# First steps of a split-float32 graph layer on one core in another order: a tile's statistics ahead of the first full V, the splits of h ahead of chunk 1's, ten warm-up matmuls in place of fourteen

## Chip, cores and metric

The kernel runs on one core of a Trainium2 chip. The metric is the device time of one execution in microseconds (us), as the median of several runs. Nothing is exchanged with other cores; inputs come from HBM and the result goes back there.

## What is computed

The reference, cut to the part that matters (N = 4096 nodes, 256 features, everything in float32):

```python
h = jnp.maximum(_layernorm(x, axis=-1), 0.0)
support = jnp.concatenate((adj @ h, adj, L0_gnn_x), axis=1)
return x + support @ weight + bias      # weight: (256 + 4096 + 256, 256)
```

With the weight cut into w1 (256 rows), w2 (4096 rows) and w3 (256 rows), this is `x + adj @ (h @ w1 + w2) + L0_gnn_x @ w3 + bias`. The kernel calls `V = h @ w1 + w2`; w3 is put behind V as one more block of rows, so that a single long product remains.

## The kernel before, in words

**Tiling.** The 4096 nodes of V are 16 pairs of 128 rows; `s` numbers the pair. The output is made in four passes of 1024 rows, each holding eight or four banks of PSUM. Each pass runs over 17 chunks: one for `L0_gnn_x` against w3 (chunk 0 of a pass) and one for each pair of V. A chunk is 128 x 2048 values, 1 MB, of the transposed adjacency.

**Split operands.** TensorE multiplies values of type float32r. To keep float32 accuracy each operand is split into a high part (ScalarE copies with rounding: `a_high`, L296, into `aH`; `xg_high`, L308; `h_high`, L314, into `hH`; `v_high`, L318; `t_high`, L323) and a low part, the value less its high part (VectorE: `a_low`, L390, into `aL`; `xg_low`, L402; `h_low`, L432, into `hL`; `v_low`, L451; `t_low`, L457). Each product is then three matmuls: high weights on high, low weights on high (L544, L545) and high weights on low (L548).

**Making V, during pass 0.** For each pair s of 256 nodes:
- VectorE takes the statistics of x: `moments` (two BN_STATS, L408), then `centre` (two BN_AGGR, L417, and two subtractions of the mean into `xc`, L423).
- ScalarE takes the deviation (`deviation`, L329), VectorE its reciprocal (`invert`, L428), and GpSimd refines it with six short instructions (`invert_root`, L239 to L247) to `rstd`.
- TensorE transposes xc (`transpose`, four instructions, L632) into `hT`; ScalarE and VectorE split it with the relu applied (`h_high`, `h_low`); TensorE projects it with w1 (`project`, twelve matmuls of 256 columns, L646 to L648) into `vP`.
- VectorE scales by rstd and adds w2 (`v_full`, L445) into `vf`, which `v_high` and `v_low` split into V.
- For six pairs (FAST = 1, 3, 6, 8, 11, 13) GpSimd also makes four combinations of blocks of vf (`combine`, L256 to L261, into `Tf`) for a Strassen-like scheme that passes 1 to 3 use; `t_high` and `t_low` split them into T.

**What sets the order.** The program of every engine is written out by hand in program order, and semaphores tie the engines together; an engine that waits holds all that stands behind it in its list. TensorE's list is: the warm-up matmuls (L654, on the identity, result unused), `transpose(0)`, `project(0)`, half a chunk 0 (`sum_half(0, 0)`), `transpose(1)`, the other half, `project(1)`, and then for each t: `transpose(t+2)`, `sum_half(t+1, 0)`, `project(t+2)`, `sum_half(t+1, 1)`. A `sum_half` is eight high matmuls that wait for aH and four low ones that wait for aL, of 512 columns each. `project(s)` waits for `h_low(s)` (L638). VectorE's list for the first pairs stands at L489 to L510 and then in the loop at L511; ScalarE's stands at L336 to L349 and in the loop at L350. There is one `Tf`, so `combine` waits for the `t_low` of the pair before. The loads are issued by SyncE (L190 to L208): x(s) waits for `centre(s-3)`, w2(s) for `v_full(s-3)`, a chunk for the `a_low` that frees its slot. The two halves of chunk 0 are loaded apart, the first by ScalarE's queue (L283), the second by SyncE's (L194).

From pass 1 on, V and T are complete, and each chunk is only split and multiplied.

Of the kernel before, what the change touches and what calls it, by code (L numbers as in the profile page):

```python
# [9 lines left out]
PAIRS = N // (2 * P)  # L10
# [2 lines left out]
CHUNKS = PASSES * STEPS  # L13
XRING = 3
EPS = 1e-5
WARMUP = 14


A22, A11, A12, A21 = range(4)
# [10 lines left out]
FAST = (1, 3, 6, 8, 11, 13)  # L30
# [15 lines left out]
def first_group(c):  # L46

    return c + sum(fast(d) for d in range(c))
# [12 lines left out]
def build(nc, xn, xt, adj, xg, w1, w2, w3, bias, out):  # L61
# [20 lines left out]
    with ctx:  # L82
# [197 lines left out]
        @block.scalar  # L280
        def _(act):
            act.dma_start(w1raw, w1).then_inc(w1_loaded, 16)
            act.dma_start(raw[:, 0, 0:2], xg[0, :, 0:2]).then_inc(xg_half_loaded, 16)  # L283
            act.wait_ge(eps_ready, 1)
            nc.scalar.activation(warm[:], eps[:], ACT.Sqrt, bias=eps[:]).then_inc(warmed, 1)

            def slot_free(g):
                if before(g) is not None:
                    act.wait_ge(summed, 4 * (before(g) + 1))

            def a_high(c):
                g = first_group(c)
                blocks = 3 if fast(c) else 4
                raw_in(act, c)
                slot_free(g)
                nc.scalar.activation(high_of(g)[:, 0:blocks], raw_of(c)[:, 0:blocks], ACT.Copy).then_inc(aH_ready, 2)  # L296
                if fast(c):
                    act.wait_ge(s_ready, sum(fast(d) for d in range(c)) + 1)
                    slot_free(g + 1)
                    nc.scalar.activation(high_of(g + 1)[:, :], S[:], ACT.Copy).then_inc(aH_ready, 2)  # L300

            def xg_high(half):
                b = slice(2 * half, 2 * half + 2)
                if half == 0:
                    act.wait_ge(xg_half_loaded, 16)
                else:
                    act.wait_ge(raw_loaded[0], 16)
                nc.scalar.activation(aH[:, 0, b], raw[:, 0, b], ACT.Copy).then_inc(aH_ready, 1)  # L308

            def h_high(s):  # L310
                act.wait_ge(hT_ready, s + 1)
                if s >= 2:
                    act.wait_ge(vP_ready, s - 1)
                nc.scalar.activation(hH[:, s % 2], hT[s % 2], ACT.Relu).then_inc(hH_ready, 1)  # L314

            def v_high(s):
                act.wait_ge(vf_ready, s + 1)
                nc.scalar.activation(V[:, :, s, 0, :], vf[:, s % 2], ACT.Copy).then_inc(vH_ready, 1)  # L318

            def t_high(s):  # L320
                n = t_before(s)
                act.wait_ge(tf_ready, n + 1)
                nc.scalar.activation(T[:, n, 0], Tf[:], ACT.Copy).then_inc(tH_ready, 1)  # L323

            def deviation(s):
                act.wait_ge(mv_ready, s + 1)
                if s >= 2:
                    act.wait_ge(r0_ready, s - 1)
                nc.scalar.activation(sd[:, s % 2], mv[:, s % 2, :, 1], ACT.Sqrt, bias=eps[:]).then_inc(sd_ready, 1)  # L329

            def first_sum(p):

                act.wait_ge(summed, 4 * first_group(last_fast(p) + 1))
                nc.scalar.activation(E[:, 0], acc[:, BA], ACT.Copy).then_inc(e0_ready, 1)

            act.wait_ge(w1_loaded, 16)  # L336
            nc.scalar.activation(w1H[:], w1raw, ACT.Copy).then_inc(w1H_ready, 1)
            deviation(0)
            act.wait_ge(w3_loaded, 16)
            nc.scalar.activation(V[:, :, PAIRS, 0, :], w3raw, ACT.Copy).then_inc(w3H_ready, 1)  # L340
            h_high(0)
            xg_high(0)
            v_high(0)
            deviation(1)
            xg_high(1)
            a_high(1)
            h_high(1)
            deviation(2)
            deviation(3)  # L349
            for t in range(PAIRS):  # L350
                if t + 2 < PAIRS:
                    h_high(t + 2)
                if t + 1 < PAIRS:
                    v_high(t + 1)
                    if t + 1 in FAST:
                        t_high(t + 1)
                a_high(t + 2)
                if t + 4 < PAIRS:
                    deviation(t + 4)
            for c in range(PAIRS + 2, CHUNKS):  # L360
                a_high(c)
                if c % STEPS == 0 and pass_of(c) >= 2:
                    first_sum(pass_of(c) - 1)
            first_sum(PASSES - 1)

        @block.vector
        def _(dve):
# [18 lines left out]
            def a_low(c):  # L386
                g = first_group(c)
                blocks = 3 if fast(c) else 4
                dve.wait_ge(aH_ready, 2 * g + 2)
                nc.vector.tensor_tensor(low_of(g)[:, 0:blocks], raw_of(c)[:, 0:blocks],  # L390
                                        high_of(g)[:, 0:blocks].bitcast(f32), ALU.subtract).then_inc(aL_ready, 2)
# [7 lines left out]
            def xg_low(half):  # L399
                b = slice(2 * half, 2 * half + 2)  # L400
                dve.wait_ge(aH_ready, half + 1)
                nc.vector.tensor_tensor(aL[:, 0, b], raw[:, 0, b], aH[:, 0, b].bitcast(f32), ALU.subtract)\  # L402
                    .then_inc(aL_ready, 1)

            def moments(s):
                dve.wait_ge(x_loaded[s % XRING], 16 * (s // XRING + 1))
                for k in range(2):
                    last = nc.vector.bn_stats(bn[:, s % 2, k, :], X[:, s % XRING, k])  # L408
                last.then_inc(bn_ready, 1)
# [16 lines left out]
            def invert(s):  # L426
                dve.wait_ge(sd_ready, s + 1)
                nc.vector.reciprocal(r0[:, s % 2], sd[:, s % 2]).then_inc(r0_ready, 1)  # L428

            def h_low(s):  # L430
                dve.wait_ge(hH_ready, s + 1)
                nc.vector.scalar_tensor_tensor(out=hL[:, s % 2], in0=hT[s % 2], scalar=0.0, in1=hH[:, s % 2].bitcast(f32),  # L432
                                               op0=ALU.max, op1=ALU.subtract).then_inc(hL_ready, 1)

            def v_full(s):
                b = s % 2
                dve.wait_ge(w2_loaded[s % XRING], 16 * (s // XRING + 1))
                dve.wait_ge(vP_ready, s + 1)
                dve.wait_ge(rstd_ready, s + 1)
                if s >= 2:  # L440
                    dve.wait_ge(vL_ready, s - 1)
                if s - 2 in FAST:
                    dve.wait_ge(tf_ready, t_before(s - 1))
                for k in range(2):
                    last = nc.vector.scalar_tensor_tensor(out=vf[:, b, k], in0=vP[b][:, k], scalar=rstd[:, b, k:k + 1],  # L445
                                                          in1=w2s[:, s % XRING, k], op0=ALU.mult, op1=ALU.add)
                last.then_inc(vf_ready, 1)

            def v_low(s):
                dve.wait_ge(vH_ready, s + 1)  # L450
                nc.vector.tensor_tensor(V[:, :, s, 1, :], vf[:, s % 2], V[:, :, s, 0, :].bitcast(f32), ALU.subtract)\  # L451
                    .then_inc(vL_ready, 1)
# [37 lines left out]
            centre(0)  # L490
            dve.wait_ge(w1H_ready, 1)
            nc.vector.tensor_tensor(w1L[:], w1raw, w1H[:].bitcast(f32), ALU.subtract).then_inc(w1L_ready, 1)
            h_low(0)
            invert(0)
            xg_low(0)
            v_full(0)
            moments(1)
            v_low(0)
            centre(1)
            xg_low(1)  # L500
            invert(1)
            a_low(1)
            h_low(1)
            moments(2)
            centre(2)
            v_full(1)
            invert(2)
            moments(3)
            centre(3)
            invert(3)  # L510
            for t in range(PAIRS):  # L511
                if t + 4 < PAIRS:
                    moments(t + 4)
                if t + 2 < PAIRS:
                    h_low(t + 2)
                if t + 1 < PAIRS:
                    v_low(t + 1)
                    if t + 1 in FAST:
                        t_low(t + 1)
                if t + 4 < PAIRS:  # L520
                    centre(t + 4)
                if t < PAIRS - 1:
                    a_low(t + 2)
                if t + 2 < PAIRS:
                    v_full(t + 2)
                if t + 4 < PAIRS:
                    invert(t + 4)
# [191 lines left out]
```

## Time and profile before

| | us |
|---|---|
| median of 3 runs | 411.33 |
| lowest and highest of them | 410.0, 413.31 |
| the profiled execution, its own time | 410.57 |
| its span, first to last instruction | 408.8 |

The span is the part that the trace covers; 1.77 us of the profiled execution lie around it. Busy time of an engine is the union of its instructions. Matmuls are pipelined, so the times of neighbouring ones overlap; the distance between two starts says more than the time of one. The bracket at the end of a timeline row gives the idle time of the engine before this row and the instruction that ended it. "x28" for the fourteen warm-up matmuls is because a float32 matmul on the identity is recorded as two instructions.

### The profile page before, as it was taken

What the parts mean: (1) busy time and instruction counts of PE and PEld (TensorE: products, weight loads), DVE (VectorE), ACT (ScalarE), POOL (GpSimd) and SP (SyncE); (2) the same over time, 40 slices, a digit from 0 to 9 for tenths busy, and PEclk for the clock granted to TensorE, in tenths of its full rate; (3) what the DMA queues carried; (4) which work ended last, traced back from release to release, by engine and by line L of the source; (5) the groups of instructions that cost most, each with busy time, mean ns of one, the idle gap of its engine ahead of it and who ended that gap; (6) DMA issues with size and microseconds to landing.
All of it is one profiled execution on the core that took longest, in us unless ns stands there. A gap on an engine that the chain in (4) does not pass through costs nothing.

```text
span 408.8 us, 4850 instructions
## 1 busy us (share of the span) xinstructions
PE 398.1 (97%) x1862; PEld 330.4 (81%) x1862; DVE 320.0 (78%) x356; ACT 184.5 (45%) x148; POOL 43.0 (11%) x135
## 2 busy tenths in 40 slices
PE   7699999999999999999999999999999999999996
PEld 6577888888888888888888888888888888888884
DVE  4789978878767799868658998688659998688654
ACT  4445436345354455355454355355552355553520
POOL 3343223423220000000000100000000100000000
PEclk9999999999999999999999999999999999999999
DMA  8956646766453988556452697556444697455002
GB/s 267 393 189 208 253 173 242 295 221 256 144 191 117 395 314 304 208 205 221 191 205 103 240 368 267 206 196 268 157 172 170 261 370 267 158 194 207 0 0 104
DMA packets 16471, 88.92 MB, mean 218 GB/s; under 512 B 1856, under 2 KB 1856, under 8 KB 6976
## 3 DMA queue, kind: packets, MB, share of 16 engines
q1 hardware_dynamic: 15120, 80.48, 53.4%
q0 software_dynamic: 1040, 7.34, 4.6%
q10 hardware_dynamic: 288, 0.79, 0.6%
q8 instruction: 15, 0.25, 0.2%
q14 instruction: 8, 0.07, 0.0%
HBM read 84.41 MB, written 4.19 MB: 217 GB/s over the span
## 4 chain that ended last, share of the span: by engine, by line
PE 93%; DVE 2%; issue 2%; ACT 1%; POOL 1%; DVEq 0%; POOLq 0%; ACTq 0%
PE acc L544 28%; PE acc L545 28%; PE acc L548 28%; PE acc L646 2%; PE acc L647 2%; PE acc L648 2%; PE acc L632 1%; PE acc L654 1%; ACT aH L296 1%; DVE vf L445 1%; DVE hL L432 0%; POOL nwt L240 0%; ACT aH L308 0%; POOL Tf L261 0%; DVE res L485 0%
## 5 line engine op out<-in xcount | busy, mean ns | idle before, releaser
L544 PE MATMUL acc<-aH,V 128*128 128x512 f32 x454 | 179.0, 394 | 0.0
L545 PE MATMUL acc<-aH,V 128*128 128x512 f32 x454 | 177.3, 391 | 0.0
L390 DVE TENSOR_TENSOR aL<-raw,aH 128x2048 fp32r<-128x2048 f32 (+1 forms) x67 | 142.7, 2146 | 40.2 <-ACT aH L296 39.8
L296 ACT ACTIVATE aH<-raw 128x2048 fp32r<-128x2048 f32 (+1 forms) x67 | 120.5, 1801 | 106.6 <-PE acc L548 106.0
L548 PE MATMUL acc<-aL,V 128*128 128x512 f32 x454 | 129.6, 391 | 0.0
L548 PEld LDWEIGHTS acc<-aL,V 128*128 128x128 f32 x454 | 85.2, 188 | 18.5
L544 PEld LDWEIGHTS acc<-aH,V 128*128 128x128 f32 x454 | 85.3, 188 | 17.9 <-ACT aH L308 0.2
L545 PEld LDWEIGHTS acc<-aH,V 128*128 128x128 f32 x454 | 85.3, 188 | 17.3
L396 DVE TENSOR_TENSOR aL<-S,aH 128x2048 fp32r<-128x2048 f32 x18 | 41.2, 2290 | 9.5 <-ACT aH L300 9.5
L300 ACT ACTIVATE aH<-S 128x2048 fp32r<-128x2048 f32 x18 | 34.6, 1920 | 29.0 <-DVE S L384 16.4
L314 ACT ACTIVATE hH<-acc 128x512 fp32r<-128x512 f32 x16 | 9.5, 595 | 50.0 <-PE acc L632 50.0
L544 PE MATMUL acc<-aH,T 128*128 128x512 f32 x72 | 28.2, 392 | 0.0
L545 PE MATMUL acc<-aH,T 128*128 128x512 f32 x72 | 28.1, 390 | 0.0
L379 DVE TENSOR_TENSOR S<-raw 128x1024 f32<-128x1024 f32 x18 | 22.0, 1221 | 0.9
L646 PE MATMUL acc<-w1H,hH 128*128 128x256 f32 x64 | 18.5, 289 | 4.2 <-DVE hL L432 4.2
L548 PE MATMUL acc<-aL,T 128*128 128x512 f32 x72 | 22.3, 391 | 0.0
L276 POOL DMA_DIRECT2D out<-res x3 | 1.7, 560 | 188.8 <-DVE res L485 188.8
L432 DVE SCALAR_TENSOR_TENSOR hL<-acc,hH 128x512 fp32r<-128x512 f32 x16 | 11.0, 689 | 13.1 <-ACT hH L314 13.0
L648 PE MATMUL acc<-w1H,hL 128*128 128x256 f32 x64 | 18.1, 283 | 0.0
L647 PE MATMUL acc<-w1L,hH 128*128 128x256 f32 x64 | 18.1, 282 | 0.0
L485 DVE SCALAR_TENSOR_TENSOR res<-acc,bias_s,res 128x512 f32<-128x512 f32 x16 | 11.8, 749 | 7.1 <-PE acc L548 7.1
L646 PEld LDWEIGHTS acc<-w1H,hH 128*128 128x128 f32 x64 | 12.2, 190 | 6.2 <-DVE hL L432 5.7
(55 smaller groups left out, 261.4 us busy)
## 6 DMA issues: line engine op xcount, KB each, us to landing
raw<-adj SPq DMA_DIRECT2D x64, 1024.0 KB, 4.9
X<-xn SPq DMA_DIRECT2D x16, 256.0 KB, 5.1
w2s<-w SPq DMA_DIRECT2D x16, 256.0 KB, 2.7
res<-xt POOLq DMA_DIRECT2D x4, 1024.0 KB, 9.2
raw<-xg SPq DMA_DIRECT2D x3, 1024.0 KB, 4.8
out<-res POOLq DMA_DIRECT2D x3, 1024.0 KB, 5.5
out<-res SPq DMA_DIRECT2D x4, 256.0 KB, 2.5
raw<-xg ACTq DMA_DIRECT2D x1, 512.0 KB, 6.7
```

The lines of the kernel that those rows point to most:

```text
L296: nc.scalar.activation(high_of(g)[:, 0:blocks], raw_of(c)[:, 0:blocks], ACT.Copy).then_inc(aH_ready, 2)
L300: nc.scalar.activation(high_of(g + 1)[:, :], S[:], ACT.Copy).then_inc(aH_ready, 2)
L379: nc.vector.tensor_tensor(S[:, S1:S3 + 1], r[:, A21:A21 + 1].to_broadcast([P, 2, G]), r[:, A22:A11 + 1], ALU.subtract).then_inc(spart, 1)
L390: nc.vector.tensor_tensor(low_of(g)[:, 0:blocks], raw_of(c)[:, 0:blocks], high_of(g)[:, 0:blocks].bitcast(f32), ALU.subtract).then_inc(aL_ ...
L396: nc.vector.tensor_tensor(low_of(g)[:, :], S[:], high_of(g)[:, :].bitcast(f32), ALU.subtract)\
L485: nc.vector.scalar_tensor_tensor(out=res[:, j], in0=acc[:, (C11 if p else 0) + j], scalar=bias_s[:, j % 2:j % 2 + 1], in1=res[:, j], op0=A ...
L544: nc.tensor.matmul(acc[:, bank], weights[0], high_of(g)[:, b], start=first, stop=False)
L545: return nc.tensor.matmul(acc[:, bank], weights[1], high_of(g)[:, b], start=False, stop=False)
L548: return nc.tensor.matmul(acc[:, bank], weights[0], low_of(g)[:, b], start=False, stop=last)
L646: nc.tensor.matmul(vP[b][:, k], hH[:, b, f, nodes], w1H[:, f, :], start=f == 0, stop=False)
L647: nc.tensor.matmul(vP[b][:, k], hH[:, b, f, nodes], w1L[:, f, :], start=False, stop=False)
L648: last = nc.tensor.matmul(vP[b][:, k], hL[:, b, f, nodes], w1H[:, f, :], start=False, stop=f == FH - 1)
```

## The change

It keeps every instruction but four warm-up matmuls and gives the lists of ScalarE and VectorE another order at the start; SyncE's, GpSimd's and, apart from the warm-ups, TensorE's are as they were. The lines of the kernel after are 2 to 4 higher than those before.

```diff
-WARMUP = 14
+WARMUP = 10
@@ ScalarE
             h_high(0)
             xg_high(0)
+            xg_high(1)
+            deviation(1)
             v_high(0)
-            deviation(1)
-            xg_high(1)
+            h_high(1)
             a_high(1)
-            h_high(1)
             deviation(2)
+            h_high(2)
+            v_high(1)
             deviation(3)
             for t in range(PAIRS):
-                if t + 2 < PAIRS:
-                    h_high(t + 2)
-                if t + 1 < PAIRS:
+                if 1 < t + 1 < PAIRS:
+                    if t + 2 < PAIRS:
+                        h_high(t + 2)
                     v_high(t + 1)
-                    if t + 1 in FAST:
-                        t_high(t + 1)
                 a_high(t + 2)
+                if t + 1 in FAST:
+                    t_high(t + 1)
                 if t + 4 < PAIRS:
                     deviation(t + 4)
@@ VectorE
+            invert(0)
             h_low(0)
-            invert(0)
             xg_low(0)
+            moments(1)
+            centre(1)
             v_full(0)
-            moments(1)
-            v_low(0)
-            centre(1)
             xg_low(1)
             invert(1)
-            a_low(1)
+            v_low(0)
             h_low(1)
             moments(2)
             centre(2)
+            a_low(1)
+            h_low(2)
             v_full(1)
             invert(2)
             moments(3)
+            v_low(1)
             centre(3)
             invert(3)
             for t in range(PAIRS):
                 if t + 4 < PAIRS:
                     moments(t + 4)
-                if t + 2 < PAIRS:
-                    h_low(t + 2)
-                if t + 1 < PAIRS:
+                if 1 < t + 1 < PAIRS:
+                    if t + 2 < PAIRS:
+                        h_low(t + 2)
                     v_low(t + 1)
-                    if t + 1 in FAST:
-                        t_low(t + 1)
                 if t + 4 < PAIRS:
                     centre(t + 4)
                 if t < PAIRS - 1:
                     a_low(t + 2)
+                if t + 1 in FAST:
+                    t_low(t + 1)
                 if t + 2 < PAIRS:
                     v_full(t + 2)
```

VectorE's list before, from the low part of h(0) to the low part of h(1). `r` is the reciprocal of `invert`, aL of 128x1024 is half of chunk 0, aL of 128x2048 is chunk 1, `V` is `v_low`:

```order
L432 SCALAR_TENSOR_TENSOR hL<-acc,hH 128x512
L428 RECIPROCAL r<-sd 128x2
L402 TENSOR_TENSOR aL<-raw,aH 128x1024
L445 SCALAR_TENSOR_TENSOR vf<-acc,rstd,w2s 128x256 x2
L408 BN_STATS bn<-X 128x6 x2
L451 TENSOR_TENSOR V<-vf,V 128x2x256
L417 BN_AGGR mv<-bn 128x2 x2
L423 TENSOR_SCALAR xc<-X,mv 128x256 x2
L402 TENSOR_TENSOR aL<-raw,aH 128x1024
L428 RECIPROCAL r<-sd 128x2
L390 TENSOR_TENSOR aL<-raw,aH 128x2048
L432 SCALAR_TENSOR_TENSOR hL<-acc,hH 128x512
```

The same stretch of VectorE's list in the kernel after:

```order
L430 RECIPROCAL r<-sd 128x2
L434 SCALAR_TENSOR_TENSOR hL<-acc,hH 128x512
L404 TENSOR_TENSOR aL<-raw,aH 128x1024
L410 BN_STATS bn<-X 128x6 x2
L419 BN_AGGR mv<-bn 128x2 x2
L425 TENSOR_SCALAR xc<-X,mv 128x256 x2
L447 SCALAR_TENSOR_TENSOR vf<-acc,rstd,w2s 128x256 x2
L404 TENSOR_TENSOR aL<-raw,aH 128x1024
L430 RECIPROCAL r<-sd 128x2
L453 TENSOR_TENSOR V<-vf,V 128x2x256
L434 SCALAR_TENSOR_TENSOR hL<-acc,hH 128x512
L410 BN_STATS bn<-X 128x6 x2
```

The statistics of x(1) and its xc now stand ahead of the first vf, the low part of V(0) stands behind chunk 0's second half, and chunk 1's aL no longer stands ahead of the low part of h(1).

VectorE's list after that, in the kernel before, from the statistics of x(2) to the low part of h(2):

```order
L408 BN_STATS bn<-X 128x6 x2
L417 BN_AGGR mv<-bn 128x2 x2
L423 TENSOR_SCALAR xc<-X,mv 128x256 x2
L445 SCALAR_TENSOR_TENSOR vf<-acc,rstd,w2s 128x256 x2
L428 RECIPROCAL r<-sd 128x2
L408 BN_STATS bn<-X 128x6 x2
L417 BN_AGGR mv<-bn 128x2 x2
L423 TENSOR_SCALAR xc<-X,mv 128x256 x2
L428 RECIPROCAL r<-sd 128x2
L408 BN_STATS bn<-X 128x6 x2
L432 SCALAR_TENSOR_TENSOR hL<-acc,hH 128x512
```

And in the kernel after, from the xc of x(2) to the statistics of x(4):

```order
L425 TENSOR_SCALAR xc<-X,mv 128x256 x2
L392 TENSOR_TENSOR aL<-raw,aH 128x2048
L434 SCALAR_TENSOR_TENSOR hL<-acc,hH 128x512
L447 SCALAR_TENSOR_TENSOR vf<-acc,rstd,w2s 128x256 x2
L430 RECIPROCAL r<-sd 128x2
L410 BN_STATS bn<-X 128x6 x2
L453 TENSOR_TENSOR V<-vf,V 128x2x256
L419 BN_AGGR mv<-bn 128x2 x2
L425 TENSOR_SCALAR xc<-X,mv 128x256 x2
L430 RECIPROCAL r<-sd 128x2
L410 BN_STATS bn<-X 128x6 x2
```

Chunk 1's aL stands here now, and the low part of h(2) follows it at once, ahead of vf(1) and of the statistics of x(3) and x(4).

ScalarE's list before, from the high part of h(0) to that of chunk 2 (`aH` of 128x1024 is half of chunk 0, `sd` is `deviation`, `V` is `v_high`, `T` is `t_high`):

```order
L314 ACTIVATE hH<-acc 128x512
L308 ACTIVATE aH<-raw 128x1024
L318 ACTIVATE V<-vf 128x2x256
L329 ACTIVATE sd<-mv,eps 128x2
L308 ACTIVATE aH<-raw 128x1024
L296 ACTIVATE aH<-raw 128x2048
L314 ACTIVATE hH<-acc 128x512
L329 ACTIVATE sd<-mv,eps 128x2 x2
L314 ACTIVATE hH<-acc 128x512
L318 ACTIVATE V<-vf 128x2x256
L323 ACTIVATE T<-Tf 128x512
L296 ACTIVATE aH<-raw 128x2048
```

The same stretch after:

```order
L314 ACTIVATE hH<-acc 128x512
L308 ACTIVATE aH<-raw 128x1024 x2
L329 ACTIVATE sd<-mv,eps 128x2
L318 ACTIVATE V<-vf 128x2x256
L314 ACTIVATE hH<-acc 128x512
L296 ACTIVATE aH<-raw 128x2048
L329 ACTIVATE sd<-mv,eps 128x2
L314 ACTIVATE hH<-acc 128x512
L318 ACTIVATE V<-vf 128x2x256
L329 ACTIVATE sd<-mv,eps 128x2
L296 ACTIVATE aH<-raw 128x2048
L323 ACTIVATE T<-Tf 128x512
```

The high part of h(1) stands ahead of chunk 1's, both halves of chunk 0 stand together, and chunk 2's high part stands ahead of T's.

## Rows read from the trace of the kernel before

**Rows 1.** Timeline of TensorE, 0 to 36 us: the rows with idle time before them

```profile
1.53 5.46 PE L654 MATMUL acc<-ident 128*128 128x128 f32 x28 [1.53 <-POOL ident L227]
...
8.84 0.38 PE L646 MATMUL acc<-w1H,hH 128*128 128x256 f32 x1 [1.41 <-DVE hL L432]
...
14.57 0.66 PE L632 MATMUL acc<-ident,xc 128*128 128x128 f32 x4 [1.30 <-DVE xc L423]
...
20.00 0.38 PE L646 MATMUL acc<-w1H,hH 128*128 128x256 f32 x1 [1.79 <-DVE hL L432]
...
25.78 0.39 PE L646 MATMUL acc<-w1H,hH 128*128 128x256 f32 x1 [0.70 <-DVE hL L432]
...
33.67 0.39 PE L646 MATMUL acc<-w1H,hH 128*128 128x256 f32 x1 [0.27 <-DVE hL L432]
```

**Rows 2.** Busy time by stretch, all engines; then PEclk, DMA share, GB/s

```profile
36.00:400.00 364.00, 364.00 (x1687) 302.15 (x1686) 291.50 (x291) 168.21 (x125) 28.74 (x93) 1.00 0.58 215
```

**Rows 3.** Chain that ended last, in order of time: start, us, what

```profile
38.12 0.44 PE acc L632 x4
...
41.34 0.12 PE acc L646
...
42.77 0.23 PE acc L544
```

**Rows 4.** Chunk 0's first half: timeline rows, and us to landing

```profile
1.17 0.46 ACTq L283 DMA_DIRECT2D raw<-xg  x1
...
raw<-xg ACTq DMA_DIRECT2D x1, 512.0 KB, 6.7
...
7.95 1.05 ACT L308 ACTIVATE aH<-raw 128x1024 fp32r<-128x1024 f32 x1
...
9.04 1.23 DVE L402 TENSOR_TENSOR aL<-raw,aH 128x1024 fp32r<-128x1024 f32 x1 [0.18 <-ACT aH L308]
```

**Rows 5.** Timeline of VectorE, 22 to 33 us

```profile
22.59 0.16 DVE L428 RECIPROCAL r<-sd 128x2 f32<-128x2 f32 x1
22.66 0.73 DVE L408 BATCH_NORM_STATS2 bn<-X 128x6 f32<-128x256 f32 x2
23.43 0.25 DVE L417 BATCH_NORM_AGGREGATE mv<-bn 128x2 f32<-128x6 f32 x2
23.79 0.63 DVE L423 TENSOR_SCALAR xc<-X,mv 128x256 f32<-128x256 f32 x2
...
25.65 0.68 DVE L451 TENSOR_TENSOR V<-vf,V 128x512 fp32r<-128x512 f32 x1
27.35 0.70 DVE L457 TENSOR_TENSOR T<-Tf,T 128x512 fp32r<-128x512 f32 x1 [1.02 <-ACT T L323]
...
29.23 2.29 DVE L390 TENSOR_TENSOR aL<-raw,aH 128x2048 fp32r<-128x2048 f32 x1 [0.29 <-ACT aH L296]
31.43 0.87 DVE L445 SCALAR_TENSOR_TENSOR vf<-acc,rstd,w2s 128x256 f32<-128x256 f32 x2
...
32.29 0.73 DVE L408 BATCH_NORM_STATS2 bn<-X 128x6 f32<-128x256 f32 x2
32.94 0.68 DVE L432 SCALAR_TENSOR_TENSOR hL<-acc,hH 128x512 fp32r<-128x512 f32 x1
```

**Rows 6.** Timeline of GpSimd and one row of VectorE, 17 to 26 us

```profile
17.06 2.29 DVE L390 TENSOR_TENSOR aL<-raw,aH 128x2048 fp32r<-128x2048 f32 x1 [0.58 <-ACT aH L296]
17.10 2.30 POOL L241 TENSOR_SCALAR nwt<-r 128x2 f32<-128x2 f32 x1
...
24.23 0.51 POOL L256 TENSOR_TENSOR Tf<-vf 128x128 f32<-128x128 f32 x1
...
25.64 1.01 POOL L261 TENSOR_TENSOR Tf<-vf,Tf 128x128 f32<-128x128 f32 x1
```

**Rows 7.** Warm-up matmuls of TensorE by stretch (L654, PE, PEld), then PEclk, DMA share, GB/s

```profile
2.00:5.00 3.00, 3.00 (x16) 3.00 (x16) 1.00 0.94 335
...
6.00:6.50 0.50, 0.50 (x7) 0.50 (x7) 1.00 0.70 164
```

## Prediction

> **What bounds the kernel now.** I read four views, in this order: the busy time by stretch, the timeline of TensorE with its idle times, the chain that ended last, and the timelines of VectorE, ScalarE and GpSimd over the first 36 us.
>
> From 36 to 400 us TensorE is busy without a break, 364.00 of 364.00 us [rows 2]. The change touches nothing that TensorE does there, so what it can move is only when that unbroken work begins. The idle times of TensorE are all in the first 34 us [rows 1]: 1.41 us before `project(0)` at 8.84, 1.30 before `transpose(1)` at 14.57, 1.79 before `project(1)` at 20.00, 0.70 before `project(2)` at 25.78 and 0.27 before `project(3)` at 33.67. All but the second are ended by `h_low`, the second by `xc`: VectorE sets the pace there. Behind 33.67 there is none. So the question is at what time `project(3)`, the last instruction that waits, can start in the new order; the end of the kernel moves by as much.
>
> How the time goes between the waits: a `transpose` takes 0.44 us, the half chunk behind it lasts until 41.34, that is 2.78 us, and a `project` 1.43 us (41.34 to 42.77) [rows 3].
>
> **The change, part by part.** *Where VectorE starts.* The first half of chunk 0 is issued at 1.17 and needs 6.7 us, so it lands at 7.87; ScalarE's `xg_high(0)` starts at 7.95, directly behind, and VectorE's `xg_low(0)` at 9.04 [rows 4]. The load is as before in the new order, so 9.04 stays, however early h(0) is ready. I count from there.
>
> *The work of VectorE from there.* Where VectorE has no wait, the next group starts 0.08 to 0.09 us before the row of the last one ends (aL takes 2.29, the next starts 2.20 later) [rows 5]. So each piece advances the engine by: half a chunk's aL 1.23 - 0.09 = 1.14 [rows 4]; a chunk's aL 2.20; statistics 0.77 with their own aggregate behind them (22.66 to 23.43), 0.65 with another instruction behind them (32.29 to 32.94); aggregate 0.36 (23.43 to 23.79); xc 0.63 - 0.08 = 0.55; `v_full` 0.79; reciprocal 0.07 (22.59 to 22.66); `v_low` and `h_low` 0.68 - 0.08 = 0.60; `t_low` 0.70 - 0.08 = 0.62 [rows 5].
>
> In the new list there stand between the start of `xg_low(0)` and that of `h_low(3)`: two half aL (2.28), statistics of x(1), x(2), x(4) at 0.77 (2.31) and of x(3), x(5) at 0.65 (1.30), four aggregates (1.44), four xc (2.20), three `v_full` (2.37), four reciprocals (0.28), two `v_low` (1.20), two `h_low` (1.20), two chunks' aL (4.40), one `t_low` (0.62). The sum is 19.60 us. Then `h_low(3)` starts at 28.64, and `project(3)` 0.73 us after it, as before (32.94 to 33.67) [rows 1, 5]: 29.37.
>
> *What could make VectorE wait on this way.* xg's second half is issued at the same place and is split by ScalarE before VectorE wants it at 12.65. `h_low(1)` stands at 9.04 + 5.42 = 14.46 in the sum. `transpose(1)` runs as soon as TensorE has done `project(0)` and half a chunk, since xc(1) is ready by 11.9: with the old start, 8.84 + 1.5 + 2.78 = 13.1; plus 0.44 and some 0.6 for ScalarE's hH (an estimate from 1.05 us for twice the columns [rows 4]) it is ready by about 14.3. `v_low(1)` follows its `v_full` with only an inverse and statistics between; `v_full`'s 0.87 plus the same 0.6 of ScalarE plus two handovers is about 1.58, against 1.51 in the list: 0.07 us of wait. With it `project(3)` starts at 29.44.
>
> *TensorE's side.* From `project(0)` at 8.84 until `project(3)` stand three projects (1.5 + 2 x 1.43), five half chunks (13.9) and three transposes (1.32): 19.6 us, so TensorE is there at 28.4 and waits about 1 us. Chunk 1's aL, which is now behind `h_low(1)`, is done at 9.04 + 7.70 + 2.20 = 18.9; TensorE wants it only behind `transpose(2)` and eight high matmuls, at about 20. Chunk 2's is done at 26.6, wanted at 27.5. So moving the chunks back costs nothing; if it did, the price of one place is 2.20 us.
>
> *Four warm-ups less.* They are 8 of 28 records in 5.46 us [rows 1], at most 1.7 us at the slow pace. TensorE is free sooner, and h(0) can be 0 to 0.7 us earlier, but 9.04 covers that: value nothing. What it may do to the clock is a rival below.
>
> *The T splits behind the chunk's.* Over the loop this moves ScalarE's `t_high` behind some 2 us of chunk work (twice the 1.05) and `t_low` behind 2.20. T is read only from pass 1 on. Before, VectorE waited 1.02 us for T's high part at 27.35 [rows 5]; a wait of that sort shifts nothing later, as TensorE has no idle behind 36 us. VectorE needs 5.8 us of these pieces per pair (6.4 with T), TensorE 7.43 us, so from `project(3)` on VectorE gains 1 us or more on TensorE with each pair: `project(4)`, at 36.9 in the new order, finds its `h_low` done before 35.5. GpSimd's and SyncE's lists are unchanged, and their waits hang on instructions that come earlier.
>
> **The sum.** `project(3)` moves from 33.67 to 29.44: 4.2 us less. The profiled execution took 410.57, so 406.3 by it; it is 0.76 below the median of 411.33, which gives 407.1. I forecast 407.1 us. A change of 1% is 4.1 us here, about what a measurement of this kernel can tell from no change, and my value lies just on this line.
>
> **Rivals.** *B: GpSimd is held, and VectorE waits for T.* The last of `combine(1)`'s instructions took 1.01 us beside `v_low`, which started 0.01 us after it, and L241 took 2.30 us beside chunk 1's aL of 2.29 us [rows 6]: GpSimd stands still while VectorE subtracts two arrays in SBUF. In the new order the reciprocal of x(2) is at 20.4; as before, `combine(1)` starts 1.64 us later (22.59 to 24.23) [rows 5, 6], plus about 0.5 us for `v_low(1)`, which now runs beside the refinement: 22.5. Its last instruction starts 1.41 us later [rows 6], at 23.9, and is over at 24.4, while chunk 2's aL starts at 24.4. If it is caught, it ends 0.3 us behind that aL, at 26.9; `t_high` takes until some 27.6, and `t_low` waits 1.1 us. Time 408.2. For it: the margin is nil. Against: it would be caught in its last tenth, and every other wait of VectorE helps it. The Trainium skill, "GPSIMD Engine Reference", Specifications, puts the shared SBUF interfaces in contention with two SBUF inputs and also with two-port modes of VectorE; the trace agrees for the first (2.30 against 2.29 us). If `xc` counted as the second, GpSimd would lose another 0.6 us and B would be certain.
>
> *C: the clock.* The granted clock reads 1.00 throughout, but the warm-ups do not run at one pace: 16 records touch the 3.00 us from 2 to 5, and 7 touch the 0.50 us from 6 [rows 7], 0.21 against 0.11 us each. So TensorE works at 1.2 GHz at first and at 2.4 GHz from some point before 6 us on. Twenty records at the slow pace end at 1.53 + 4.27 = 5.8, so the change of pace may not have come when the warm-ups end, and only short work follows. Then `transpose(0)` (+0.44), `project(0)` (+1.43) and say four matmuls of the first half chunk (+0.9) run at half pace: 2.8 us, of which some 1.1 are covered by the earlier start and by the wait for 14.46; `h_low(1)` and all behind it come 1.7 us later. Time 408.8. Against: the pace had risen by 6 us, within 0.2 us of where ten warm-ups end. The skill's "TensorE: Matmul & The Clock Gate", Part 1, says that "the default state is throttled, and activity releases the throttle", and that the count of slow matmuls differs from run to run with the phase at the start; by it some executions of the new kernel would show C and others A.
>
> *D: slower.* The place is again the pace, the price half of the time it stays slow. TensorE has 19.6 us of work from 8.84 to `project(3)`, and 24.8 us until the old 33.67: 5.2 us of room, used up if 1.2 GHz lasts 10.4 us, until about 19.3. From there on the new order is slower; until 25 it gives 414.2, over 1% slower from about 27.5 on. Against: at half pace TensorE has no idle between 9 and 19 us, and under unbroken work it reached the full pace within the warm-ups before.
>
> **How the numbers follow.** A 0.48, B 0.18, C 0.28, D 0.06. The low end is the bound by TensorE: if VectorE loses nothing and h(0) is 0.66 us earlier, `project(3)` could start at 27.8, 5.9 us less, 405.4 on the median. The high end is B and C together, 409.9. A lies on both sides of the 1% line; I give faster 0.41 (most of A), same 0.56, slower 0.03 (half of D).
>
> **What would show it.** Right: `project(3)` starts at 29.0 to 29.8, VectorE has under 0.5 us of idle from 9.04 to there, `transpose(1)` starts near 13, no idle on TensorE behind `project(3)`. B: a row of L263 or L265 on GpSimd (the old L259, L261) of over 2 us beside chunk 2's aL, and an idle of 1 us before the first `t_low`. C: `project(0)`'s starts 0.21 us apart instead of 0.12. The forecast is wrong if VectorE waits for another load (x or a chunk), if TensorE waits at `project(4)` or later, or if `xg_low(0)` does not start near 9.0.

## The result, and the profile after

The new kernel takes 406.28 us (median of 4, 406.15 to 407.14) against 410.75 of the kernel before (4 runs, 410.0 to 413.31): ratio 0.9883, 95% interval [0.9855, 0.9912]. Forecast were 407.1 us. Measured once more (`new_again`, below) the ratio is 0.9907 [0.9879, 0.9934]; so the change is worth about 1%, where the forecast put it, though `project(3)` did not start where the forecast had it and two of its steps did not hold. The two medians lie 1.05 us apart; the half clock described below falls in some executions and not in others, and a difference of that size between two medians of few runs says little.

| | before | after |
|---|---|---|
| profiled execution, us | 410.57 | 407.14 |
| its span | 408.8 | 405.3 |
| start of `project(3)` | 33.67 | 30.22 |
| span less that start | 375.1 | 375.1 |

The last row is the main finding of the comparison: from `project(3)` to the end both profiles take the same 375.1 us, so all 3.4 us come from what stands ahead of it. The rows of TensorE's timeline in the kernel after that have idle time before them, which answer to [rows 1]:

```profile
1.53 3.92 PE L658 MATMUL acc<-ident 128*128 128x128 f32 x20 [1.53 <-POOL ident L227]
5.74 0.66 PE L636 MATMUL acc<-ident,xc 128*128 128x128 f32 x4 [0.30 <-DVE xc L425]
7.81 0.48 PE L650 MATMUL acc<-w1H,hH 128*128 128x256 f32 x1 [1.41 <-DVE hL L434]
...
30.22 0.39 PE L650 MATMUL acc<-w1H,hH 128*128 128x256 f32 x1 [1.18 <-DVE hL L434]
```

Behind the warm-ups there were five waits and now there are three, one of them a new one of 0.30 us ahead of `transpose(0)`. The idle of 1.30, 1.79 and 0.70 us before `transpose(1)`, `project(1)` and `project(2)` is gone; 0.27 us before `project(3)` became 1.18. The stretch behind it, as in [rows 2], shows no gap (PE, PEld, DVE, ACT and POOL busy, then the granted clock, DMA share, GB/s):

```profile
36.00:396.50 360.50, 360.50 (x1670) 299.26 (x1669) 288.24 (x285) 167.31 (x124) 28.15 (x91) 1.00 0.58 215
```

VectorE's timeline after, to be laid beside [rows 4] and [rows 5]:

```profile
9.05 1.23 DVE L404 TENSOR_TENSOR aL<-raw,aH 128x1024 fp32r<-128x1024 f32 x1 [1.29 <-ACT aH L308]
...
14.91 0.69 DVE L434 SCALAR_TENSOR_TENSOR hL<-acc,hH 128x512 fp32r<-128x512 f32 x1 [0.45 <-ACT hH L314]
...
19.56 0.69 DVE L434 SCALAR_TENSOR_TENSOR hL<-acc,hH 128x512 fp32r<-128x512 f32 x1
...
24.44 0.82 DVE L425 TENSOR_SCALAR xc<-X,mv 128x256 f32<-128x256 f32 x2
25.19 2.28 DVE L392 TENSOR_TENSOR aL<-raw,aH 128x2048 fp32r<-128x2048 f32 x1
27.39 0.68 DVE L459 TENSOR_TENSOR T<-Tf,T 128x512 fp32r<-128x512 f32 x1
...
29.50 0.67 DVE L434 SCALAR_TENSOR_TENSOR hL<-acc,hH 128x512 fp32r<-128x512 f32 x1
```

Between 9.05 and `h_low(3)` at 29.50 its list takes 20.45 us, of which one wait of 0.45 us is marked, at `h_low(1)`. ScalarE's timeline says what stood behind the start at 9.05, and what `h_low(1)` and `h_low(2)` came behind:

```profile
7.96 1.06 ACT L308 ACTIVATE aH<-raw 128x1024 fp32r<-128x1024 f32 x1 [0.93 <-DMA raw<-xg]
...
14.28 0.60 ACT L314 ACTIVATE hH<-acc 128x512 fp32r<-128x512 f32 x1 [0.95 <-PE acc L636]
...
18.93 0.60 ACT L314 ACTIVATE hH<-acc 128x512 fp32r<-128x512 f32 x1 [2.06 <-PE acc L636]
```

The start waited for the load of chunk 0. The high parts of h(1) and h(2) waited for TensorE's transposes, which came behind its unbroken work from `project(0)` on. So up to `h_low(2)` at 19.56 the path in this profile runs through TensorE, and from there to `project(3)` through VectorE's list. Why TensorE was late stands in the stretches of the kernel after (columns as above):

```profile
6.00:7.00 1.00, 0.40 (x4) 0.16 (x2) 0.36 (x2) 0.90 (x2) 0.57 (x1) 1.00 0.80 193
...
8.00:9.00 1.00, 1.00 (x6) 1.00 (x7) 0.00 (x0) 1.00 (x1) 0.76 (x5) 0.50 0.96 367
9.00:10.00 1.00, 1.00 (x6) 1.00 (x6) 0.95 (x1) 0.02 (x1) 0.10 (x1) 0.50 1.06 438
10.00:12.00 2.00, 2.00 (x9) 1.71 (x8) 1.93 (x8) 0.72 (x1) 0.00 (x0) 0.66 1.01 424
```

TensorE had little to do from 5.5 to 7.8 us, and the granted clock is 0.50, 1.2 GHz, from about 8 until 11.4 us; `project(0)` and part of the first half chunk ran at it. This is a form of rival C, in this one profile: the pace had risen during the warm-ups (20 records in 3.92 us, where 0.21 us each would be 4.3) and fell again.

### The profile page after: what moved, and what is told of

Same layout as the page of the kernel before. It is cut to its first block, busy times and chain, and to the rows that moved or that the text cites. A ratio compares the mean times of both kernels' runs of the same rounds, so it can differ in the third digit from the quotient of the medians.

```text
span 405.3 us, 4834 instructions
## 1 busy us (share of the span) xinstructions
PE 397.2 (98%) x1854; PEld 330.5 (82%) x1854; DVE 319.8 (79%) x356; ACT 184.8 (46%) x148; POOL 43.1 (11%) x135
## 4 chain that ended last, share of the span: by engine, by line
PE 95%; DVE 3%; issue 1%; DMA 1%; ACT 0%; DVEq 0%
PE acc L548 29%; PE acc L549 29%; PE acc L552 29%; PE acc L650 2%; PE acc L652 2%; PE acc L651 2%; PE acc L636 2%; DMA X<-xn 1%; DVE bn L410 1%; DVE vf L447 0%; DVE xc L425 0%; DVE hL L434 0%; ACT hH L314 0%; DVE mv L419 0%; DVE res L487 0%
## 5 line engine op out<-in xcount | busy, mean ns | idle before, releaser
L548 PEld LDWEIGHTS acc<-aH,T 128*128 128x128 f32 x72 | 13.5, 188 | 3.0
```

What stands on the lines that cost most here:

```text
L548: nc.tensor.matmul(acc[:, bank], weights[0], high_of(g)[:, b], start=first, stop=False)
```

## The experiments

All are ratios to the kernel before on the same chip. In each profile `project(3)`'s start and the span can be laid beside the table above. Span less that start is 375.1 us again in six more profiles: `warm14_new` (span 405.4), `warm10_old` (407.9), `t_first` (406.6), `stats_only` (407.1), `h1_only` (408.4) and `pool_late` (404.6).

**The warm-ups in the new order (warm14_new).**

```diff
-WARMUP = 10
+WARMUP = 14
```

> The new order with fourteen warm-ups. Theory (the order of VectorE's list is the whole gain, warm-ups are covered by chunk 0's landing): 0.988 of the kernel before, within 0.2 us of the new kernel's 406.28, and project(3) at 29.4 where the clock does not fall in the first 12 us. Rival (the four warm-ups less are part of the gain, as h(0) comes 0.7 us earlier): 406.9 to 407.2. Second rival (ten are too few and the clock falls more often): faster than the new kernel, 405.8, and no stretch of granted clock 0.50 between 2 and 20 us.

Measured: 407.62 us (6 runs, 406.33 to 407.89), 0.991 [0.9891, 0.9929]. The median lies 1.3 us above 406.28, against the theory, but only 0.3 above the 407.33 of the repetition, and the interval overlaps both of the new kernel's; what four warm-ups cost in the new order is not settled by the times. There is no stretch at the half clock, and yet `project(3)` starts at 30.33 and not at 29.4 as expected. TensorE's and ScalarE's timelines of this kernel:

```profile
1.53 6.09 PE L658 MATMUL acc<-ident 128*128 128x128 f32 x28 [1.53 <-POOL ident L227]
...
9.47 0.39 PE L650 MATMUL acc<-w1H,hH 128*128 128x256 f32 x1 [1.41 <-DVE hL L434]
...
30.33 0.39 PE L650 MATMUL acc<-w1H,hH 128*128 128x256 f32 x1 [1.18 <-DVE hL L434]
```

```profile
8.09 0.60 ACT L314 ACTIVATE hH<-acc 128x512 fp32r<-128x512 f32 x1 [1.71 <-PE acc L636]
8.59 1.05 ACT L308 ACTIVATE aH<-raw 128x1024 fp32r<-128x1024 f32 x1
```

Here the warm-ups took 6.09 us and not 5.46, and `xg_high(0)` starts at 8.59 behind `h_high(0)`, with no wait for its load: here h(0), not the landing, sets the start of the chain. VectorE starts at 9.67, 0.62 us later than in the kernel after, whose `project(3)` is only 0.11 us earlier because it lost time to the half clock.

**The warm-ups in the old order (warm10_old).**

```diff
-WARMUP = 14
+WARMUP = 10
```

> The old order with ten warm-ups. Theory: same as before within 0.3 us (ratio 0.999 to 1.001), because project(1) at 20.00 waits for VectorE, which stands behind chunk 1's aL. Rival (earlier h(0) carries through): 0.7 us less, 0.998. If the clock falls to 0.50 for some us about project(0), the old order should lose nothing either, since transpose(1) waits for xc(1) at 14.5 anyway.

Measured: 410.17 us (12 runs), 0.9977 [0.9964, 0.999]. The rival is right: the earlier h(0) carries through, in the profile by 0.86 us. TensorE's `project(3)`, ScalarE's `xg_high(0)` and VectorE's first vf:

```profile
32.81 0.39 PE L646 MATMUL acc<-w1H,hH 128*128 128x256 f32 x1 [0.26 <-DVE hL L432]
```

```profile
7.51 1.06 ACT L308 ACTIVATE aH<-raw 128x1024 fp32r<-128x1024 f32 x1 [0.42 <-DMA raw<-xg]
```

```profile
10.58 0.88 DVE L445 SCALAR_TENSOR_TENSOR vf<-acc,rstd,w2s 128x256 f32<-128x256 f32 x2 [0.75 <-POOL rstd L247]
```

The same row of the kernel before:

```profile
11.44 0.88 DVE L445 SCALAR_TENSOR_TENSOR vf<-acc,rstd,w2s 128x256 f32<-128x256 f32 x2 [1.18 <-POOL rstd L247]
```

The landing explains only half of it: VectorE's first aL starts 0.44 us earlier (8.60 against 9.04), the first vf 0.86 us. In the old order the reciprocal of x(0) stands behind `h_low(0)`, GpSimd makes rstd from it, and vf waits for rstd; on this path h(0) does not pass through the load at all. In the new order `invert(0)` stands ahead of `h_low(0)`, and vf waits for nothing.

In this profile, as in that of the kernel after, ScalarE waits for the load, which landed here at 7.5; with fourteen warm-ups it began at 7.95, 8.09, 8.21, 8.57 and 8.59 in five profiles, each time directly behind h(0). Landing and h(0) both shift from one execution to the next, and the later of them sets the start of chunk 0's aL.

**The T splits put back (t_first).**

```diff
-                a_high(t + 2)
                 if t + 1 in FAST:
                     t_high(t + 1)
+                a_high(t + 2)
@@
-                if t < PAIRS - 1:
-                    a_low(t + 2)
                 if t + 1 in FAST:
                     t_low(t + 1)
+                if t < PAIRS - 1:
+                    a_low(t + 2)
```

> The new kernel with the T splits of ScalarE and VectorE put back ahead of the chunk's. The prediction costed this move at nothing: 406.3. Rival, from the new trace (GpSimd's last combination ends at 25.12, so t_high ends at 25.8, chunk 2's aH at 27.6 and its aL starts at 27.65 in place of 25.19): project(3) 1.9 us later, 408.2, with an idle of some 1.5 us of VectorE before the first t_low and another before chunk 2's aL.

Measured: 408.4 us (10 runs), 0.9942 [0.9924, 0.9959]. So the move that the prediction costed at nothing is worth 1.1 to 2.1 us in the new order, by the two medians of the new kernel (407.33 and 406.28). Executions with a mean clock of 0.998 or more give 1.8 to 2.2 us (408.07 to 408.37 against 406.14 to 406.30), and in the profiles `project(3)` is 1.24 us later, although the kernel after had the half clock in its own. ScalarE's and TensorE's timelines of this kernel:

```profile
24.48 0.63 ACT L323 ACTIVATE T<-Tf 128x512 fp32r<-128x512 f32 x1 [2.23 <-POOL Tf L261]
25.02 1.89 ACT L296 ACTIVATE aH<-raw 128x2048 fp32r<-128x2048 f32 x1
```

```profile
27.06 0.47 PE L548 MATMUL acc<-aH,V 128*128 128x512 f32 x1 [2.12 <-ACT aH L296]
...
31.46 0.38 PE L650 MATMUL acc<-w1H,hH 128*128 128x256 f32 x1 [0.90 <-DVE hL L434]
```

ScalarE stands 2.23 us at GpSimd's combination with chunk 2 loaded and queued behind it, and TensorE then stands 2.12 us for that chunk's high part.

**The same move alone in the old kernel (t_only).** The loop of the new kernel for the T splits, everything else and the warm-ups as before.

```diff
                     v_high(t + 1)
-                    if t + 1 in FAST:
-                        t_high(t + 1)
                 a_high(t + 2)
+                if t + 1 in FAST:
+                    t_high(t + 1)
```

(and the same for `t_low` behind `a_low`)

> The old kernel, fourteen warm-ups, with only the T splits moved behind the chunk's in the loop. In the old kernel chunk 2's aL would start at 27.15 in place of 29.23, so h_low(3) 1.5 us earlier, but TensorE reaches project(3) only 0.27 us before it gets it. Theory (the move pays only once h(1) and h(2) are early): 0.3 us, ratio 0.999. Rival (the parts add up, the 1.9 us lost in t_first come from here alone): 409.0, 0.995.

Measured: 410.44 us (12 runs), 0.9983 [0.9969, 0.9998]: 0.7 us, less than the 1.1 to 2.1 that undoing it costs in the new order. The interval holds the theory's 0.999 and not the rival's 0.995. The last idle row of TensorE in the first 45 us is this one; the wait of 0.27 us before `project(3)` is gone, and there is no more to gain there:

```profile
26.04 0.38 PE L646 MATMUL acc<-w1H,hH 128*128 128x256 f32 x1 [0.70 <-DVE hL L432]
```

**The statistics alone (stats_only)** and **the splits of h(1) alone (h1_only)**, each in the old kernel with fourteen warm-ups.

```diff
# stats_only, VectorE (ScalarE: xg_high(1), deviation(1), v_high(0), a_high(1), h_high(1))
+            moments(1)
+            centre(1)
             v_full(0)
-            moments(1)
-            v_low(0)
-            centre(1)
             xg_low(1)
             invert(1)
+            v_low(0)
             a_low(1)
```

```diff
# h1_only, VectorE (ScalarE: h_high(1) ahead of a_high(1))
-            a_low(1)
             h_low(1)
             moments(2)
             centre(2)
+            a_low(1)
```

> The old kernel, fourteen warm-ups, with only the first part of the change: statistics of x(1) and chunk 0's second half ahead of v_full(0)'s split; chunk 1's aL stays ahead of h(1)'s low part, and the loop stays as it was. Theory (pieces of VectorE's list): xc(1) at 11.9 lets chunk 1's aH start at 13.3 and its aL at 15.3, h_low(1) at 17.5 against 19.26; project(1) 1.75 us earlier and all behind it as well: ratio 0.9957, 409.0. Rival (the gain needs the h splits moved too, the 1.75 us is eaten at the wait for T): under 0.5 us, 0.999.

> The old kernel, fourteen warm-ups, with only the h(1) splits put ahead of chunk 1's (ScalarE: h_high(1) before a_high(1); VectorE: h_low(1), statistics of x(2), then a_low(1)). xc(1) is still late. Theory (pieces of VectorE's list): chunk 1's aL 18.7 to 20.9, v_full(1) at 20.9 against 21.80, so all behind 0.9 us earlier: ratio 0.9978, 410.0. Rival (h(1)'s earlier low part carries through, 2.2 us): 0.9947.

Measured: stats_only 409.31 us (12 runs), 0.9964 [0.995, 0.9979]; h1_only 410.21 us (12 runs), 0.9978 [0.9963, 0.9993]. Both intervals hold what the sum over VectorE's list gave (0.9957 and 0.9978). TensorE's `project(1)` and `project(3)` of stats_only, 1.70 us earlier both:

```profile
18.30 0.39 PE L646 MATMUL acc<-w1H,hH 128*128 128x256 f32 x1 [1.71 <-DVE hL L432]
...
31.97 0.38 PE L646 MATMUL acc<-w1H,hH 128*128 128x256 f32 x1 [0.26 <-DVE hL L432]
```

In stats_only the statistics of x(1) fill the time in which VectorE waited 1.18 us for rstd before: its first vf, at 11.91, waits for nothing. In the profile of h1_only `project(3)` starts at 33.33, only 0.34 earlier, but `project(0)` at 9.46 instead of 8.84; against that start it is 0.96 us earlier.

**The new kernel again (new_again).** No edit.

> The new kernel unchanged, on the same chip as the three others, as their measure: 406.2 to 406.4, ratio 0.989; executions with a mean clock of 0.994 to 0.996 up to 1 us above those at 1.00.

Measured: 407.33 us (6 runs, 406.14 to 408.87), 0.9907. Over both measurements, the five of ten executions with a mean granted clock of 0.998 or more took 406.14 to 406.30, the other five (0.994, 0.995) 407.14 to 408.87. The expectation of at most 1 us between them was too small. Its profile, 408.87 us, shows a fall of the clock at another place, at the end of the idle before `project(3)`:

```profile
30.60 0.58 PE L650 MATMUL acc<-w1H,hH 128*128 128x256 f32 x1 [1.93 <-DVE hL L434]
```

```profile
26.00:30.00 4.00, 2.55 (x10) 1.42 (x8) 3.67 (x8) 1.55 (x3) 3.33 (x10) 1.00 0.34 108
30.00:33.00 3.00, 2.40 (x11) 2.40 (x12) 2.89 (x7) 1.57 (x2) 0.32 (x2) 0.55 0.96 358
```

There nothing covers it: span less start is 376.5 instead of 375.1, 1.4 us for the half clock. VectorE's timeline has one wait between its first aL and `project(3)`:

```profile
29.21 0.75 DVE L410 BATCH_NORM_STATS2 bn<-X 128x6 f32<-128x256 f32 x2 [0.33 <-DMA X<-xn]
```

The prediction named a wait of VectorE for another load as a sign of being wrong; here it is, for x(5). Chunk 0's first half also landed late in this execution (`xg_high(0)` at 8.65 behind its load, VectorE's first aL at 9.74), so both loads and not only the clock made it long.

**The low part of h(3) at once (h3_early, h3_again).** In the new kernel, VectorE only:

```diff
-                    if t + 2 < PAIRS:
+                    if 1 < t and t + 2 < PAIRS:
                         h_low(t + 2)
@@
                     a_low(t + 2)
+                if t == 0:
+                    h_low(3)
                 if t + 1 in FAST:
                     t_low(t + 1)
```

> The new kernel with the low part of h(3) right behind chunk 2's aL, ahead of t_low(1), v_full(2) and the statistics of x(5). Theory (VectorE's list alone holds project(3) back, TensorE idles 1.18 us there): that idle goes, project(3) 1.2 us earlier, no new idle behind it, 405.1, ratio 0.986. Rival (the pieces that it passes, vf(2) and V(2), are then late for chunk 3, or x(6) lands late because its load hangs on them): an idle of 0.6 us before half chunk 3 or project(4), gain under 0.6 us.

> h3_early once more, as the measure for warm6_h3 and to repeat its ratio of 0.9864: 405.1 to 405.9 at an undisturbed clock, no idle of TensorE behind project(0).

Measured: 405.86 us (6 runs), 0.9864 [0.9841, 0.9888], and again 406.09 us (6 runs), 0.9876 [0.9851, 0.9901]. The lowest of its twelve executions is 405.13, the lowest of ten of the new kernel 406.14. TensorE's and VectorE's timelines of h3_early:

```profile
7.84 0.39 PE L652 MATMUL acc<-w1H,hH 128*128 128x256 f32 x1 [1.41 <-DVE hL L434]
...
36.44 0.39 PE L652 MATMUL acc<-w1H,hH 128*128 128x256 f32 x1 [0.80 <-DVE hL L434]
...
51.73 0.39 PE L652 MATMUL acc<-w1H,hH 128*128 128x256 f32 x1 [0.24 <-DVE hL L434]
```

```profile
35.04 0.75 DVE L410 BATCH_NORM_STATS2 bn<-X 128x6 f32<-128x256 f32 x2 [0.33 <-DMA X<-xn]
```

The idle before `project(3)` went, and 0.80 and 0.24 us of idle came before `project(4)` and `project(6)`: the rival was right too. Between the executions with a mean clock of 0.998 or more, the median gain is 0.4 us for the first measurement (405.86 against 406.27), where 1.2 were expected. The two intervals overlap those of the new kernel, so a gain over it is likely, by both medians and both lowest times, and not proven. The profile of h3_again, an execution of 409.01 us, had the half clock from 8.2 to 15.0 us, with an idle of 2.35 us before `project(0)` at 8.99: ScalarE had waited 1.49 us for w3, which stands ahead of `h_high(0)` in its list.

**Six warm-ups (warm6_h3).** h3_early with

```diff
-WARMUP = 10
+WARMUP = 6
```

> h3_early with six warm-ups in place of ten. In h3_early TensorE has no idle behind project(0), so what the clock costs shows in full. Theory (the pace must be earned before project(0), rival C of the prediction): the six end near 4.1 us, the idle before transpose(0) comes at half pace, project(0) and part of the first half chunk run at 0.21 and 0.43 us a matmul, 2 us or more in all: 407.5 to 408, with a granted clock of 0.50 over several us. Rival (transpose(0) waits for xc(0) at 5.7 anyway and the clock rises as before): same as h3_again within 0.3 us.

Measured: 407.61 us (6 runs), 0.9902 [0.9881, 0.9922], 1.5 us above h3_again. TensorE's timeline:

```profile
5.49 1.11 PE L638 MATMUL acc<-ident,xc 128*128 128x128 f32 x4 [1.03 <-DVE xc L425]
8.02 0.58 PE L652 MATMUL acc<-w1H,hH 128*128 128x256 f32 x1 [1.41 <-DVE hL L434]
8.39 0.41 PE L653 MATMUL acc<-w1L,hH 128*128 128x256 f32 x1
8.61 0.41 PE L654 MATMUL acc<-w1H,hL 128*128 128x256 f32 x1
```

`project(0)`'s matmuls start 0.21 us apart, as rival C said, while the granted clock reads 1.00 throughout this profile: the row does not show this half pace. The expected rows of 0.50 did not appear. The 1.5 us are less than the 2 us or more that the theory gave, and the interval overlaps that of h3_again, so the cost of too few warm-ups is likely and not proven; the profiled execution took 406.3 us.

**Holding GpSimd (pool_late, pool_hold).** In the new kernel, three and twelve memsets of an unused buffer:

```diff
             for s in range(PAIRS):
                 if s + 1 < PAIRS:
                     invert_root(s + 1)
+                if s == 1:
+                    for i in range(3):        # pool_hold: 12, of a quarter of the size
+                        nc.gpsimd.memset(dm[:, i], 0.0)
                 if s in FAST:
                     combine(s)
```

> The new kernel with three short memsets of an unused buffer on GpSimd ahead of combine(1), some 0.5 us. It tests rival B of the prediction, the hold of GpSimd by chunk 2's aL: theory, combine's last instruction is caught by that aL and takes 2.3 us or more, t_low(1) waits 0.8 to 1.1 us, project(3) later by as much: 407.2, 0.9 us over the new kernel on the same chip. Rival (0.5 us later is within the slack, T's high part is waited for only 2.2 us later): no difference.

> The new kernel with twelve short memsets on GpSimd ahead of combine(1). The three of pool_late moved it by 0.3 us only and its last instruction still ended before chunk 2's aL began. Twelve cost 1.1 us: theory (rival B of the prediction): the third or fourth of combine's instructions is held by chunk 2's aL for over 2 us, t_high(1) follows at about 27.3, t_low(1) waits 0.8 us or more, and project(3) is later by as much: 407.2. Rival: no difference to the new kernel's 406.3 (project(3) not later than 30).

Measured: pool_late 406.62 us (6 runs), 0.989 [0.9869, 0.9912]; pool_hold 407.69 us (6 runs), 0.9906 [0.9886, 0.9926]. Neither reached what it was made for; both have GpSimd's last combination done before chunk 2's aL starts. The rows of GpSimd and VectorE in pool_hold:

```profile
22.04 0.62 POOL L273 MEMSET dm<- 128x16 f32 x12
...
24.04 0.54 POOL L262 TENSOR_TENSOR Tf<-vf,Tf 128x128 f32<-128x128 f32 x1
```

```profile
21.61 1.19 DVE L429 TENSOR_SCALAR xc<-X,mv 128x256 f32<-128x256 f32 x2
...
24.64 2.28 DVE L396 TENSOR_TENSOR aL<-raw,aH 128x2048 fp32r<-128x2048 f32 x1
26.84 0.68 DVE L463 TENSOR_TENSOR T<-Tf,T 128x512 fp32r<-128x512 f32 x1
```

Twelve memsets took 0.62 us and not 1.1 (and VectorE's xc beside them 1.19 instead of 0.63, so that the aL came later as well), and the last combination ended at 24.58, before the aL at 24.64; `t_low(1)` waited for nothing. That pool_hold's median is near the 407.2 of the theory proves nothing for it: its profile has the half clock behind `project(3)`, as new_again's. The price of B is not measured.

## Why the prediction was right, and where it was not

- **The bound.** That the end moves as `project(3)` does, and that TensorE has no idle behind it, holds in the orders that keep the wait there: 375.1 us from there on, and 376.5 and 376.6 where the half clock fell behind it (new_again, pool_hold). h3_early took the wait away and brought others behind it. That VectorE's list holds `project(3)` is right for the last 10 us ahead of it; ahead of `h_low(2)` TensorE held it in the profile of the kernel after, which the prediction had only in rival C.
- **Where `project(3)` starts.** Forecast were 29.44, and 29.0 to 29.8 as the sign of being right; the profile has 30.22, outside. The executions at an undisturbed clock had spans of 404.4 and 404.5 us, which less 375.1 puts it at about 29.3 to 29.4 in them, an estimate. The list is longer than the sum (below), so in them VectorE's first aL must have stood earlier than 9.04, as at 8.55 in pool_late; two errors then cancel, which is luck. In the profiles with ten warm-ups it stands at 8.55 to 9.74.
- **The total.** By the profiled execution the sum gave 406.3; 407.1 came from adding the 0.76 us by which the median of three, 411.33, lay above it. With the fourth run the median before is 410.75, and 406.28 is what was measured: the addition was the part that was off, and the nearness of 407.1 is luck in that part.
- **The sum over VectorE's list.** 19.60 us were worked out from its first half aL to `h_low(3)`, and 0.07 of wait. The profile after has 20.45, of which 0.45 is the wait for hH(1); so 20.0 without it, 0.4 over the sum. Nearly all of that is seen: xc took 0.82 us beside GpSimd's combination, for 0.63 before, and `h_low(2)` started at 19.56, 0.18 us behind the place that the list gives it, behind hH(2). In pool_late no wait is marked and the clock did not fall, and the list from 8.55 takes 20.22 us, 0.6 over the sum, of which 0.3 are the memsets beside one xc (0.90) and 0.2 the xc beside the combination; so the list was counted 0.2 us too short for what GpSimd costs VectorE. TensorE's row there:

```profile
29.50 0.38 PE L654 MATMUL acc<-w1H,hH 128*128 128x256 f32 x1 [1.51 <-DVE hL L438]
```

- **"9.04 covers that: value nothing" (four warm-ups less): wrong.** In the profile of the kernel after, the sentence before it came true to the letter: h(0) was 1.0 us earlier and VectorE's first aL stood at 9.05, because ScalarE waited 0.93 us for the load. But I read the landing at 7.87 as the one cause of [rows 4], where the row has no wait on it and h(0) ended at the same moment. The load was in between 7.4 and 8.7 in the profiles, and with fourteen warm-ups h(0) came as late or later. In the old order h(0) had a second path, over rstd, that the prediction did not look at. So the warm-ups, valued at nothing, are worth 0.8 us in the old order (0.9977); in the new order the medians say 0.3 to 1.3 us, with overlapping intervals.
- **"The T splits behind the chunk's ... a wait of that sort shifts nothing later": wrong for the first of them.** The argument was made for the loop, where TensorE is the bound. At t = 0 it is not: undoing the move gives 408.4 against 406.3 to 407.3. What stands in its place is a wait of ScalarE for GpSimd (2.23 us) with chunk 2 queued behind it. The sum had already used the new place of `t_low(1)` without saying what the old one would cost, so the total came out right and its division did not.
- **The parts.** Ratios of the parts alone are 0.9977 (warm-ups), 0.9964 (statistics), 0.9978 (h(1)), 0.9983 (T): together 1.0%, against 1.2% and 0.9% for the whole. They add up about, within the intervals, but by chance in part, since T alone gives less than it costs to undo it.
- **Case C** was given 0.28 and 1.7 us. A lowered mean clock (0.995 and less) came in five of ten executions; where in the kernel it fell is known for two. In the profile of the new kernel it delayed VectorE by the 0.45 us at `h_low(1)` and the 0.18 us at `h_low(2)`, 0.6 us and not 1.7, since `project(0)` was 1.0 us earlier than before; that execution took 0.85 to 0.99 us more than the other three, and the rest is not assigned. Where the fall came behind `project(3)` 1.4 us were lost in full. In h3_again VectorE waited 2.60 us for hH(1), and the late w3 has a part in that. Case B did not occur: 25.12 against 25.19, the margin is as thin as worked out. Case D did not occur.

## What to carry to other kernels

Where one engine works without a break to the end, find the last instruction on it that waits; an edit ahead of it is worth what it moves that instruction, as long as no new wait comes behind it, as it did in h3_early. A row without a wait in front says that its engine came no earlier than what it needed; where a transfer landed a moment before, both may be the bound, each in some executions, and each has to be followed on every path that it feeds. Moving one piece in a list is to be priced in the new list, not in the old one: the T splits were worth 0.7 us alone and 1.1 to 2.1 among the others.

## What the runs showed of the hardware

- VectorE's and GpSimd's instructions lengthen each other: `xc` on 256 columns twice took 0.82 us beside `combine(1)`, 1.19 beside the twelve memsets of pool_hold and the first combination, and 0.61 to 0.64 where GpSimd was idle or ran instructions of two columns. So 0.2 us of GpSimd's work, thought to be covered, was paid by VectorE. GpSimd stands still beside VectorE's subtraction of two arrays in SBUF: an instruction of 0.19 us took 2.12 beside chunk 2's aL. The row of the kernel after:

```profile
25.40 2.12 POOL L240 TENSOR_SCALAR nwt<-mv 128x2 f32<-128x2 f32 x1
```

- The half clock came during or behind idles of TensorE between short pieces of work before 9 us (0.30 and 1.41 us in the kernel after; 0.41 and 2.35 us in h3_again), and in or behind idles of 1.50 and 1.93 us before `project(3)` (pool_hold, new_again), and not each time: pool_late had an idle of 1.51 us there and kept the full clock. What decides it from one execution to the next was not settled. The Trainium skill ("TensorE: Matmul & The Clock Gate", Part 1) has the transition vary from run to run for the same kernel, and these runs agree: five of ten executions of the new kernel have a mean granted clock of 0.995 or less.
- The granted clock can read 1.00 while TensorE works at half pace: in warm6_h3 it does so throughout, with `project(0)`'s matmuls 0.21 us apart against 0.12 in the kernel before.
- A memset of 128x16 on GpSimd cost 0.05 us each in a row of twelve (0.62 us).
